# Decoder block: the second batch's loads issued in the last projection group, and the experts' first norm and router woven into the last two batches' steps

## What was changed

In the last projection group the sync engine also issues the loads of batch 1's queries, keys and relative rows; the first step's move of these loads is gone. The load of the experts' first four batches and first weights is issued at the end of step B-3, where it was inside step B-2. The norm's moments and powers stand in step B-2, its normalization, squares, transposes and splits in step B-1, with the centroid transposes (now in another bank) and the router product; the logits are computed at the start of the last step. Ahead of the first expert product TensorE waits for the last batch's x2. The order of set-up work on ScalarE, VectorE and GpSimd changes with it. The functions `unit`, `logits_out`, `norm_max`, `logits`, `clear`, `cw_hi`, `cw_lo`, `route`, `logits_t` and `cent_t` keep their instructions, and are handed to phase_mix in `lead`.

```diff
# projections, sync: begin_load and the last group
+                if n == 4:
+                    sp.wait_ge(qk_ok, 1)
+                    sp.dma_start(begin["qt"].rearrange("p g t -> p (g t)"), q_d[1]).then_inc(ld["qk"], DMA)
+                    sp.dma_start(begin["kt"].rearrange("p g t -> p (g t)"), k_d[1]).then_inc(ld["qk"], DMA)
+                    sp.wait_ge(add_ok, HG)
+                    for p in parts(T):
+                        sp.dma_start(begin["rel"][p], relative(rel_d[1], p)).then_inc(ld["rel"], DMA)
...
                     store_r(g, 3)
+                    begin_load(4)
# phase_mix
-        p_n = [p_pt[0], p_pt[1], p_o, p_up[0]]
+        p_n = [p_pt[0], p_pt[1], p_o, p_att]
# sync
-                    if move is load_x and isinstance(i, int) and i == B - 2:
-                        sp.wait_ge(add_ok, HG * B)
-                        sp.wait_ge(st_x2, 2 * DMA * GB)
-                        norm.load(sp, 0)
-                        experts_load(sp)
...
-            step(-2, 0)
+                if at(i, B - 3):
+                    sp.wait_ge(add_ok, HG * B)
+                    sp.wait_ge(st_x2, 2 * DMA * GB)
+                    norm.load(sp, 0)
+                    experts_load(sp)
# gpsimd (the old order stood in the last step)
+                if at(i, B - 2):
+                    norm.scale(pool, 0)
                     norm.centroid_power(pool)
-                    norm.scale(pool, 0)
+                if at(i, B - 1):
+                    lead["unit"](pool, 0)
# scalar
-                if final(i):
-                    norm.centroid_squares(act)
-                    for b in range(GB):
-                        norm.hi(act, 0, 0, b, p_n[b])
-                    for b in range(GB):
-                        norm.square(act, 0, b)
...
+                if at(i, B - 2):
+                    norm.centroid_squares(act)
+                if at(i, B - 1):
+                    for b in range(GB):
+                        norm.square(act, 0, b)
...
+                    if at(i, B - 1):
+                        for n in range(GB):
+                            norm.hi(act, 0, 0, n, p_n[n])
+                        lead["cw_hi"](act)
...
+                if at(i, B - 1):
+                    lead["logits_out"](act, 0, p_o)
# vector
+                if at(i, B - 1):
                     norm.normalize(dve, 0)
                     norm.centroid_scale(dve)
+                if at(i, B):
+                    lead["logits"](dve, 0, p_pt[1])
...
+                if at(i, B - 1):
+                    lead["norm_max"](dve, 0)
                     for b in range(GB):
                         norm.lo(dve, 0, 0, b, p_n[b])
+                    lead["cw_lo"](dve)
...
+                if at(i, B - 2):
+                    for half in range(2):
+                        norm.moments(dve, 0, half)
+                    norm.centroid_max(dve)
+                    lead["clear"](dve)
# tensor, norm_t
-                pe.wait_ge(gelu_ok, 2 * B)
+                pe.wait_ge(sum_ok, B)
# tensor, step
+                    if stage is gelu_t and at(i, B - 1):
+                        pe.wait_ge(sem("p4_cwlo_ok"), 1)
+                        lead["route"](pe, 0, 0, p_o)
                     if there(b):
                         stage(b)
-                if final(i):
-                    norm_t()
+                    if stage is attention and at(i, B - 1):
+                        norm_t()
+                        pe.wait_ge(xtev_ok, B)
+                        lead["cent_t"](pe)
+                    if stage is gelu_t and at(i, B - 1):
+                        pe.wait_ge(sem("p4_lgt_ok"), 1)
+                        lead["logits_t"](pe, 0, p_pt[1])
# phase_experts
+        p_cw = p_h[1][:, 0:DC * 2 * E]
-        SEL_SET, CW_SET, B2_SET = 2, 3, 4
+        CW_SET, SEL_SET, B2_SET = 2, 3, 4
# gpsimd, before the groups
             pool.wait_ge(set_ok, 3)
+            pool.wait_ge(sem("p3_up_ok"), 2 * B)
             split(1)
-            unit(0)
+            pool.wait_ge(sem("p3_dn_ok"), B)
             split(3)
# scalar, before the groups
+            split(0)
+            split(1)
             act.wait_ge(set_ok, 3)
             nc.scalar.activation(sel[:], sel_f[:], ACT.Copy).then_inc(set_up, 1)
...
-            split(0)
-            split(1)
             act.wait_ge(ld_c, 4 * DMA)
             nc.scalar.activation(b2_op[:], b2_raw[:], ACT.Copy).then_inc(set_up, 1)
-            route(0)
+            gates_exp(0)
             split(2)
             split(3)
-            gates_exp(0)
             gates_hi(0, 0)
# vector, before the groups
             split(0)
-            norm_max(0)
+            gates(0)
...
-            logits(0)
-            gates(0)
             split(2)
             gates_lo(0, 0)
# tensor, before the groups
-            pe.wait_ge(cn_ok, 1)
...
-            pe.wait_ge(cwlo_ok, 1)
-            route(0, 0)
-            pe.wait_ge(lgt_ok, 1)
-            logits_t(0)
+            pe.wait_ge(sem("p3_x2_ok"), B)
             up(0, 0, 0)
             gates_t(0)
             up(0, 0, 1)
```

More of the change, by code:

```diff
@@ L147, in experts_load @@
                              w1[0].rearrange("(c p) f -> p c f", p=P)[:, cs, :]).then_inc(sem(f"p4_ld_w{n}"), DMA)
+        lead = {}
         mix = phase_mix(nc, sem, x, ctx_n, ctx_t, ident, gate, npow, eps, first, norm, experts_load, q_d, k_d, v_d,
-                  mem_d, rel_d, x2_d)
+                  mem_d, rel_d, x2_d, lead)
         ahead.close()
-        experts = phase_experts(nc, sem, w1, b1, w2, b2, w_raw, ident, npow, norm, arena, x2_d, out)
+        experts = phase_experts(nc, sem, w1, b1, w2, b2, w_raw, ident, npow, norm, arena, x2_d, out, lead)
         with nc.Block() as block:
@@ L939, in phase_mix @@
 def phase_mix(nc, sem, x, ctx_n, ctx_t, ident, gate, npow, eps, first, norm, experts_load, q_d, k_d, v_d, mem_d,
-              rel_d, x2_d):
+              rel_d, x2_d, lead):
     with ExitStack() as ctx:
@@ L1008, in left, with at @@
             return there(b) and not (isinstance(b, int) and b == 0)
-        def final(i):
-            return isinstance(i, int) and i == B
+        def at(i, n):
+            return isinstance(i, int) and i == n
         def stored(eng):
@@ L1406, in step, with phase_experts @@
                                  (project, i + 1), (gelu_t, i)):
+                    if stage is gelu_t and at(i, B - 1):
+                        pe.wait_ge(sem("p4_cwlo_ok"), 1)
+                        lead["route"](pe, 0, 0, p_o)
                     if there(b):
                         stage(b)
-                if final(i):
-                    norm_t()
+                    if stage is attention and at(i, B - 1):
[5 more added lines that the diff above has]
+                        lead["logits_t"](pe, 0, p_pt[1])
             steps(pe, step)
         return Stage(sync, gpsimd, scalar, vector, tensor)
-def phase_experts(nc, sem, w1, b1, w2, b2, w_raw, ident, npow, norm, arena, x2_d, out):
+def phase_experts(nc, sem, w1, b1, w2, b2, w_raw, ident, npow, norm, arena, x2_d, out, lead):
     NPC = 4 * E
@@ L1548, in sync, with unit @@
                 sp.wait_ge(st_o[n], DMA * NG * GB)
+        def unit(pool, g):
+            pool.wait_ge(ssmax_ok, g + 1)
+            if not first(g):
+                pool.wait_ge(gates_ok, g)
+            nc.gpsimd.tensor_tensor(rx[:], ss[:], npow[0:T, :], ALU.pow).then_inc(rx_ok, 1)
         def gpsimd(pool):
@@ L1553, in split @@
                 nc.gpsimd.tensor_tensor(piece(n)[2], raw(n), f32(piece(n)[1]), ALU.subtract).then_inc(wlo_ok[1], 1)
[L1555 to L1559, removed]
             def ffn(g, par, before, more):
@@ L1567, in ffn @@
                     if more and f == NORM:
-                        unit(g + 1)
+                        unit(pool, g + 1)
             nc.gpsimd.memset(b2_raw[:], 0.0).then_inc(zero, 1)
@@ L1577, in gpsimd, with cw_hi, logits_out @@
             pool.wait_ge(set_ok, 3)
+            pool.wait_ge(sem("p3_up_ok"), 2 * B)
             split(1)
-            unit(0)
+            pool.wait_ge(sem("p3_dn_ok"), B)
             split(3)
             groups(pool, ffn)
+        def cw_hi(act):
+            act.wait_ge(ct_ok, 1)
+            nc.scalar.activation(cw[:, :, 0:2 * E], p_cw.rearrange("p (c e) -> p c e", c=DC), ACT.Copy).then_inc(set_up, 1)
+        def logits_out(act, g, bank):
+            act.wait_ge(lgp_ok, g + 1)
+            nc.scalar.activation(lgt[:], bank[0:4 * E, 0:GT], ACT.Copy).then_inc(lgt_ok, 1)
         def scalar(act):
@@ L1586, in split @@
                 nc.scalar.activation(piece(n)[1], raw(n), ACT.Copy).then_inc(whi_ok, 1)
-            def route(g):
-                act.wait_ge(lgp_ok, g + 1)
-                nc.scalar.activation(lgt[:], p_m[0:4 * E, 0:GT], ACT.Copy).then_inc(lgt_ok, 1)
             def gates_exp(g):
@@ L1619, in ffn @@
                         if f == ROUTE:
-                            route(g + 1)
+                            logits_out(act, g + 1, p_m)
```

(99 more changed lines are left out.)

## The computation

```python
# each _layernorm has eps 1e-5 and no scale
x = x + attn(_layernorm(x))             # 16 heads of 32, relative positions, softmax, plus a gated
                                        # global term from elu(q)+1, M and z; output weight Wo, bias bo
h = einsum('eth,efh->etf', _layernorm(x), ctx)       # per batch e: 100 x 722
x = x + einsum('etf,efh->eth', gelu(h), ctx)
# experts: y = _layernorm(x)
logits = einsum('bsd,ed->bse', y / norm(y), centroids / norm(centroids)) \
       + einsum('bsd,ed->bse', y, w_route)
gates = top_2_softmax(logits)                        # 8 experts
h = gelu(einsum('bsd,edh->bseh', y, w1) + b1)        # 8 x 256
x = x + einsum('bse,bsed->bsd', gates, einsum('bseh,ehd->bsed', h, w2) + b2)
```

## Baseline

| what | value |
|---|---|
| time, median of 3 | 1628.73 us |
| profiled execution | 1626.8 us, its span 1625.0 us |
| TensorE matmul busy | 1529.1 us, 94% |
| VectorE, ScalarE, GpSimd busy | 841.8, 786.5, 226.9 us |
| granted TensorE clock, mean | 0.984 |
| DMA | 262.00 MB, mean 161 GB/s |
| last relative-position store issued (first phase) | 351.38 us |
| first gate rows of the experts (L1791) on TensorE | 987.04 us |

### One profiled run, no edit

The page is one execution under the profiler, slowest core; times in us unless marked ns, Lnnn a source line. Parts: engine busy times, 40 slices in busy tenths (PEclk is TensorE's granted clock), DMA queues, the critical chain, the costliest instruction groups (busy, mean ns, idle before and its releaser), DMA issues.

```text
span 1625.0 us, 29538 instructions
## 1 busy us (share of the span) xinstructions
PE 1529.1 (94%) x10132; PEld 1230.0 (76%) x10132; DVE 841.8 (52%) x1603; ACT 786.5 (48%) x2055; POOL 226.9 (14%) x296
## 2 busy tenths in 40 slices
PE   5999999976999999999999988999999999999997
PEld 4888888854555555555555548899999999999997
DVE  6666666654545555555555435554444443435332
ACT  4555555554777677767776624422222222222211
POOL 1000000012223222332232212200000000000000
PEclk9999999997999999999999999999999999999999
DMA  5777666679899999899989843411111111111011
GB/s 149 246 238 226 225 225 224 203 240 274 236 270 250 272 279 270 247 274 280 267 250 273 256 111 107 122 37 31 31 31 33 31 31 32 32 31 41 1 41 31
DMA packets 163308, 262.00 MB, mean 161 GB/s; under 512 B 61778, under 2 KB 90578, under 8 KB 160030
## 3 DMA queue, kind: packets, MB, share of 16 engines
q1 hardware_dynamic: 163230, 260.97, 55.0%
HBM read 180.86 MB, written 80.08 MB: 161 GB/s over the span
## 4 chain that ended last, share of the span: by engine, by line
PE 84%; DVE 5%; ACT 4%; DMA 4%; issue 2%; POOL 1%; SPq 0%; ACTq 0%; DVEq 0%; POOLq 0%
PE p_px L1390 10%; PE p_pup L1363 10%; PE p_pout L56 5%; PE p_ph L56 5%; PE p_ring L56 5%; PE p_ph L57 5%; PE p_ph L58 5%; PE p_pout L58 5%; PE p_pout L57 5%; PE p_ring L57 5%; PE p_ring L58 5%; PE p_ppt L1316 3%; PE p_pr L857 3%; DMA p_w_raw<-in_w 2%; PE p_po L58 2%
## 5 line engine op out<-in xcount | busy, mean ns | idle before, releaser
L1608 ACT ACTIVATE arena<-p_ph,p_b_col 128x400 f32<-128x400 f32 x128 | 76.0, 594 | 390.6 <-PE p_ph L58 390.5
L1707 DVE TENSOR_TENSOR arena<-arena,p_pg 128x400 f32<-128x400 f32 x128 | 72.9, 569 | 319.4 <-ACT arena L1608 317.3
L1170 ACT ACTIVATE p_k<-p_k,p_smax 100x100 f32<-100x100 f32 x496 | 179.7, 364 | 37.8 <-DVE p_smax L1219 37.8
L56 PE MATMUL p_pout<-p_hg_hi,p_w_lo 128*128 128x400 f32 x512 | 183.2, 358 | 2.0 <-DVE p_hg_lo L1713 1.9
L58 PE MATMUL p_pout<-p_hg_hi,p_w_hi 128*128 128x400 f32 x512 | 176.4, 344 | 0.0
L57 PE MATMUL p_pout<-p_hg_lo,p_w_hi 128*128 128x400 f32 x512 | 176.2, 344 | 0.0
L1390 PE MATMUL p_px<-p_cn_raw,p_gt 128*100 128x512 f32 (+1 forms) x384 | 172.9, 600 | 0.5 <-ACT p_gt L1190 0.5
L1363 PE MATMUL p_pup<-p_ct_raw,p_xnt 128*100 128x360 f32 (+1 forms) x512 | 163.0, 471 | 0.1
L1363 PEld LDWEIGHTS p_pup<-p_ct_raw,p_xnt 128*100 128x100 f32 x512 | 82.4, 166 | 67.0 <-issue 5.1
L1390 PEld LDWEIGHTS p_px<-p_cn_raw,p_gt 128*100 128x100 f32 (+1 forms) x384 | 62.0, 168 | 86.3 <-issue 85.9
L557 ACT ACTIVATE p_rs<-p_pr 100x1592 f32<-100x1592 f32 x64 | 96.4, 1506 | 45.3 <-PE p_pr L857 41.7
(11 more groups left out here) (253 smaller groups left out, 3373.7 us busy)
## 6 DMA issues: line engine op xcount, KB each, us to landing
p_ct_raw<-in_ctx_t SPq DMA_DIRECT2D x32, 1444.0 KB, 6.4
p_cn_raw<-in_ctx_n SPq DMA_DIRECT2D x32, 1280.0 KB
rel_scratch<-p_rs SPq DMA_DIRECT2D x32, 1194.0 KB
p_xt<-rel_scratch SPq DMA_DIRECT2D x32, 600.0 KB
p_w_raw<-in_w SPq DMA_DIRECT2D x32, 256.0 KB, 2.7
q_scratch<-p_q SPq DMA_DIRECT2D x8, 800.0 KB, 5.2
k_scratch<-p_k SPq DMA_DIRECT2D x8, 800.0 KB, 7.9
mem_scratch<-p_w_raw SPq DMA_DIRECT2D x8, 800.0 KB, 3.9
```

Source lines behind the costliest of these rows:

```text
L56: nc.tensor.matmul(out, w[1], x[0], start=first, stop=False)
L1170: last = nc.scalar.activation(sc[:, h, :], sc[:, h, :], ACT.Exp, bias=nmax[:, h:h + 1], scale=SCALE, accum_out=sums[:, h:h + 1])
L1608: nc.scalar.activation(h[:, f % 2, :], p_h[f % 2][:, 0:GT], ACT.Gelu, bias=b1_col[:, f:f + 1]).then_inc(gelu_ok, 1)
L1707: nc.vector.tensor_tensor(h[:, f % 2, :], h[:, f % 2, :], p_g[:, 0:GT], ALU.mult).then_inc(mul_ok, 1)
```

## A guess before measuring

The prediction took TensorE, busy 94% of the span, as the bound, so only its standstills could give time. Its terms were 1628.7 - 9 - 3 = 1616.7 us, put down as 1616.5, range 1609 to 1622.

## Measured

Faster: a run takes 0.77% less time than it did.

The changed kernel takes 1616.45 us (median of 4 runs, 1615.57 to 1620.69) where the kernel before took 1628.53 us (median of 4, 1628.24 to 1629.84): 12.1 us less, a ratio of 0.9923 with a 95% interval of 0.9903 to 0.9943. The span of its profiled execution is 1614.0 us, 11.0 us under that of before, and the busy time of TensorE is the same (1529.2 us against 1529.1). So the gain is time in which TensorE stood still, not less work.

What follows compares the result with a forecast made beforehand.

Steps and rivals of the forecast that it cites:

- First handover: From the projections to the per-batch steps: early loads let the output product begin near 371.5 instead of 380.27, about 9 us less.
- The steps are bound by TensorE, so this stays.: Per-batch steps behind the first output product: TensorE bounds them, so the gain of about 9 us is kept.
- adds 3.5 to 4 us and hides 0.9, so the last down product is about 3 us later: Last step: norm transposes and router product add 3.5 to 4 us of TensorE work, hide about 0.9 us of waits.
- land 1 to 2 us later: Steps to experts: biases and weight pieces 2 and 3, issued behind the last store, land 1 to 2 us later than 979.19.
- The gate wait: Ahead of the first gate rows: the 2.78 us wait stays in part, since the gates' exponential waits for the biases.
- First gate rows near 983.5: Start of the experts: the first gate rows come near 983.5 instead of 987.04, about 3.5 us less.
- The weight stream takes back perhaps 0.5: Experts: of the 3.5 us won at the first gate rows, the weight stream takes back perhaps 0.5 us.
- 9 and 3 us: The two terms of the sum: 9 us less at the projections-to-steps handover, 3 us less at the steps-to-experts handover.

## Review

### Why the prediction was right, and where its terms were off

The main cause of the 12.1 us is the early issue of the second batch's loads: with these loads alone the kernel took 1618.40 us, 9.8 us less than before, and with the weaving alone 1626.16 us, 2.0 us less. (Weaving is the work of the experts' first norm and router, done inside the last per-batch steps.)

- **First handover, "about 9 us less".** Right in mechanism and near in size. The reasoning was that not the whole wait of 13.3 us can be won, since behind it VectorE must split the output weight (until 365.2 us) and add the relative rows before it can finish the first batch's attention sum. The output product was forecast near 371.5 and came at 371.99 instead of 380.27 (8.3 us less). The chain behind the split was a little longer than forecast: additions, maximum and attention sum took 6.7 us where the forecast had 5.8, since VectorE also waited 0.74 and 0.24 us for TensorE's transposes. In the next step another 1.6 us were won, as the wait for the gelu fell from 2.78 to 1.21 us, so the steps ran 9.6 us earlier to their end. This is one execution: in three profiled executions of other kernels with the same early loads the steps were 8.2, 8.1 and 4.4 us earlier. In the kernel before, TensorE went on at 371.27 when the keys had come, but VectorE waited 8.99 us for the relative rows and went on only at 374.35, 3 us later. That both loads are needed was shown directly: with queries and keys early and the relative rows as before, TensorE's wait for the keys fell to 1.95 us, and the time stayed at 1627.40 us (ratio 0.9995, 0.9983 to 1.0007).
- **"The steps are bound by TensorE, so this stays."** Right: the distance between the kernels changed by 0.1 us from batch 1 to batch 30.
- **The woven work "adds 3.5 to 4 us and hides 0.9, so the last down product is about 3 us later".** The direction was right, the term too small: from batch 30's first context product to the last down product the kernel took 24.98 us before and 29.47 after, 4.5 us more. About 1.1 us of it were missed and lie in the step before: the norm's moments stand ahead of the last batch's own norm on VectorE, and waited 4.17 us for their data, so TensorE's wait for that norm grew from 2.69 to 3.82 us. VectorE, in the changed kernel:

```profile
932.74 2.47 DVE L244 BATCH_NORM_STATS2 p_stats<-p_xt 100x6 f32<-100x512 f32 x4 [4.17 <-DMA p_xt<-x_scratch]
```

- **The loads behind the last store "land 1 to 2 us later", and the exponential waits for the biases.** Right in kind. ScalarE waited 8.27 us for the biases, and took the pieces at 971.83 instead of 979.19, 7.4 us earlier while the steps were 9.6 us earlier: 2.2 us later by comparison. The gate wait was forecast to stay in part; it grew, from 2.78 to 3.25 us. But here the expert product ahead of it took 1.5 us less than before (next point but one), so the wait began sooner by that much; in two other executions with the same weaving, where that product ran at a lower clock, the wait was 1.79 and 2.24 us.
- **"First gate rows near 983.5".** The forecast counted that row from the old end of the steps and left out the 9 us of the first handover; it came at 974.70. The place was wrong by 8.8 us and the difference used in the sum was not: less the 9.6 us of the first handover, the row is 2.7 us earlier, where 3.5 were forecast.
- **"The weight stream takes back perhaps 0.5".** Too small: 1.3 us were given back within the first expert group, and in its first two stretches the clock took them, not the weight stream. The windows between the first three gate rows show it (window, its length, busy time of PE, of PEld, which are TensorE's weight loads, of DVE, ACT and POOL, the granted TensorE clock, the DMA share, GB/s). Before:

```profile
987.04:992.31 5.27, 3.34 (x18) 2.96 (x18) 4.71 (x8) 1.17 (x3) 1.26 (x1) 1.00 0.14 45
992.31:1001.82 9.51, 9.13 (x51) 8.80 (x50) 8.50 (x20) 4.24 (x7) 4.02 (x4) 1.00 0.41 116
```

After:

```profile
974.70:981.77 7.07, 5.29 (x18) 4.96 (x18) 5.06 (x10) 3.52 (x6) 1.29 (x1) 0.65 0.44 142
981.77:991.57 9.80, 9.80 (x50) 9.79 (x49) 7.58 (x18) 3.61 (x6) 4.02 (x4) 0.91 0.33 107
```

  The clock stood at its lower level, 1.2 GHz, in the whole first down product, so its twelve matmuls started 0.333 us apart instead of 0.183, which is 1.8 us; the next stretch lost 0.3 us more, and the four stretches behind it, up to the seventh gate row, gave 0.8 us back. TensorE had stood 1.58, 3.25, 1.73 and 1.77 us shortly before. (The Trainium skill, "TensorE: Matmul & The Clock Gate", section "What's actually happening", gives 1.2 GHz as the idle level; the spacing of 400 columns in 0.333 us agrees.)

  The low clock is no new loss, though: the kernel before had it in the two expert products ahead of its first gate rows, and the changed kernel only in the second of them. Before:

```profile
976.16:980.14 3.98, 3.98 (x13) 3.61 (x12) 1.75 (x13) 0.95 (x2) 0.00 (x0) 0.58 0.67 151
982.92:987.04 4.12, 4.12 (x16) 3.99 (x17) 1.10 (x2) 3.21 (x5) 0.00 (x0) 0.59 0.40 127
```

After:

```profile
963.26:965.70 2.44, 2.44 (x12) 2.10 (x12) 0.00 (x0) 0.00 (x0) 0.00 (x0) 1.00 0.49 108
968.95:972.97 4.02, 4.02 (x16) 3.46 (x16) 1.14 (x2) 1.15 (x2) 0.00 (x0) 0.63 0.72 155
```

  So the first expert product was 1.5 us shorter (2.44 instead of 3.98), which is more than half of the 2.7 us at the first gate rows, and the first down product then 1.8 us longer. Nor is the high clock in the first product a property of the change: with the weaving alone this product took 4.01 us at a granted clock of 0.57. The stretches of low clock stand in other places from execution to execution. Whether the 1.8 us can be had back stays open: with 16 matmuls put into the 3.25 us wait the kernel took 1617.89 us (ratio 0.9939, 0.9916 to 0.9962), the clock fell again at the waits of 1.96 and 1.77 us behind them, and later rows took longer at full clock; the interval doesn't exclude a gain of 1 to 2 us.

The forecast terms, 9 and 3 us, gave 1616.7, put down as 1616.5, against 1616.45 measured. That the total is so near is luck: in the profiled executions the terms were 9.6 and 1.4 us, 11.0 together, so the first was too small and the second twice too large, and the four runs of the changed kernel lie between 1615.57 and 1620.69 us. What was right is the mechanism of the large term.

### What to carry to other kernels

At the border of two stages, look for loads that are issued in the new stage's first step although their data are long in memory and their buffers are free: here the DMA engines idled for about 3 us, and the loads were then issued 9.2 us later than they could be, behind 3 MB of other transfers. When a long wait names one load, follow the program order of every engine behind it, look for a load that another engine gets later still, and move all loads of that step together; the one named alone may be worth nothing (1627.40 us here, ratio 0.9995). When work is woven into the last steps of a stage, look also at the loads that feed the next stage: here those left behind the last store made ScalarE wait 8.27 us for the biases; how much time that costs stays open.

### What the runs showed that was not expected

- The gain of the early loads varied between executions of nearly the same program: the steps were 9.6, 8.1, 8.2 and 4.4 us earlier than in the kernel before (the changed kernel; the loads alone; the changed kernel with two weight pieces loaded ahead of the next batches; the changed kernel with 16 more matmuls). It was set in the first one or two steps and then stayed. In the execution with 4.4 us, the first full step took 24.94 us instead of 20.7, with a granted clock of 0.79 instead of 0.93; in the ones with about 8 us, TensorE waited 1.8 us for the next values.
- Single drops of the clock came at waits that were harmless elsewhere. In the execution with the loads alone, one wait of 1.9 us in the experts' third group was followed by a stretch at a granted clock of 0.81, and cost 1.6 us; the same wait, 1.8 us long, cost nothing in the kernel before (window, length, busy times, granted clock, DMA share and GB/s, as above):

```profile
1214.85:1224.07 9.22, 9.22 (x41) 9.07 (x42) 3.88 (x8) 1.19 (x2) 0.00 (x0) 0.81 0.01 3
```

```profile
1223.57:1231.18 7.61, 7.61 (x41) 7.58 (x42) 3.88 (x8) 1.19 (x2) 0.00 (x0) 1.00 0.01 3
```

  The first line is the kernel with the loads alone, the second the kernel before: the same 41 matmuls, 9.22 against 7.61 us. It happened twice in that execution, the second time behind a wait of 1.76 us, and the two make up 3.1 us. This is one reason why single executions differ by several microseconds.
